# Two head blocks instead of one through ScalarE's accumulating exp, and a new hand-written order of steps, in a two-layer cross-attention kernel

## The chip, the cores and the metric

One Trainium2 chip, all 8 cores, no traffic between them. The metric is device time in microseconds of the slowest core, so what is worth something is what shortens the core that comes in last. Before the change: 101.78 us, the median of 3 runs (101.77 to 101.85).

## The reference

Two transformer layers on x of 4 x 256 tokens x 128, with a context of 4 x 64 x 96, all in fp32. Layer 0 has 16 heads of width 8 and biases everywhere, layer 1 has 16 heads of width 64 and a gated feed-forward.

```python
# layer 0
x = x + mha(ln1(x), ln1(x))              # self attention, 16 heads of 8
x = x + mha(ln2(x), context)             # cross attention, 64 keys
x = x + gelu(ln3(x) @ w1.T + b1) @ w2.T + b2
# layer 1
x = attn(ln(x, g1, b1), ln(x, g1, b1)) + x   # 16 heads of 64, 256 keys
x = attn(ln(x, g2, b2), context) + x         # 64 keys
h = ln(x, g3, b3) @ Wp + bp; a, gate = split(h)
x = (a * gelu(gate)) @ Wf + bf + x
```

Every attention is softmax(q k^T * scale) v, with the maximum of each row taken out.

## The kernel before

Two cores share a batch element. Each computes the whole of layer 0 and the keys and values of layer 1 for all 256 tokens (two tiles of 128, `QT`), and layer 1's queries, cross attention and feed-forward for its own 128 rows only.

The six phases are `sa0`, `ca0`, `ff0`, `sa1`, `ca1`, `ff1`; `pre` marks work that depends on weights and context alone. The order of all work is one list of steps, `ORDER` (L86 to L95). PE, ACT and DVE each walk the same list, and each issues its own part of every step, in that order, and waits by semaphores. So moving one word of the list moves an instruction on up to three in-order engines at once. POOL has its own fixed sequence by phase, the transfers are issued by SP and ACT at the start.

The 8 banks of PSUM are dealt out by `Banks` (L168) along the list: each step that needs a bank takes the one that comes free first by the list, and PE waits until the former user of it was read out (`free`). `released_at` says at which step that is: a `wo0` bank, for instance, is released only by the `up` of the next phase (the step that reads the residual and adds the bias row), and the bank of `k0` by the last `km`.

The steps that this case speaks of:

- `ln`, `nm`, `T`: mean and variance of a tile (DVE L837 to L841), the inverse root on POOL (L971), the normalised tile z (DVE L854), its transpose on PE (L364), and h with scale and shift (DVE L894).
- `up`: the residual plus a bias row into xb (DVE L887), which the closing product of the next phase adds by way of the identity (PE L351).
- `hot`: two products of 128x128 with 128x256 zeros on PE, into a bank that nobody reads (L546). They keep PE busy.
- `bs`, `k0`, `q0`, `v0`: biases, keys, queries and values of layer 0 (PE L372, L379, L385). ACT writes qd (L694), the values (L690) and, in three steps `km`, three of the four masked copies of the keys (L701); DVE writes the first one (L863). The `v0` product waits for the transfer of wv.
- `b0`, `c0`, `a0`, `pv0`, `o0`: scores by query (PE L396), whose maxima DVE takes (L867); scores by key (PE L407); the maxima subtracted from them on PE (L417), and the exp on ACT (L704); the product with the values (L429); the transpose back (L453) and the normalising on DVE (L825, L828).
- `oT`, `wo0`: transpose of the attention's output (PE L459, copied by ACT L729) and its closing product (PE L351 and L465).
- `ck0`: keys and values of the context for layer 0 (PE L471, L472; three ACT instructions, L734 to L739). `ck1`, `cv1`, `g1`, `vw`: the same for layer 1 (PE L479, L497, L489; ACT L746, L747, L753).
- `wt`: four transposes of layer 1's query and key weights (PE L575). ACT copies the banks of `wt` 0 and 2 (L765), DVE those of 1 and 3 (L927).
- `q0c`, `b2`, `c2`, `a2`, `pvc0`: cross attention of layer 0 (PE L504, ACT L756; PE L512, L521, L530; DVE L871; POOL L988; ACT L707; PE L440).
- `s1`: scores of four heads against 64 keys (PE L538). `nr`: their sums and inverses (DVE L918, L920), then the multiplication by the inverse, on POOL for blocks 0 to 2 (L994), on DVE for block 3 (L923). `pT`: transpose (PE L544), copied by ACT (L721). `pvc1`: product with the values (PE L656).
- `wp`, `w2` of `ff1`: the last feed-forward (PE L666, L566).

Cross attention of layer 1 treats its four head blocks in one of two ways. A block in `ACT_ROWS` costs DVE one reduction (the negated maximum, L906), and ACT four exps of 64 columns, each with the maximum as its bias and the sum as its accumulator (L714). Every other block costs DVE a maximum (L908), a subtraction (L910) and a sum (L918), and ACT one exp of 256 columns (L718).

```python
# ACT, a block in ACT_ROWS
for g in range(4):
    keys = slice(g * KEYS, (g + 1) * KEYS)
    ins = act.activation(pq[:, i, keys], ps[:, keys], ACT.Exp, bias=mxq[:, i, g:g + 1], accum_out=rsum[:, i, g:g + 1])
```

Of the kernel before, what the change touches and what calls it, by code (L numbers as in the profile page):

```python
# [40 lines left out]
SCALE0, SCALE1 = HD0 ** -0.5, HD1 ** -0.5  # L41
BANK = 512
RING = 8
ACT_ROWS = (0,)
DVE_WT = (1, 3)
DVE_K1 = (1, 3)
DVE_T1 = ()
# [36 lines left out]


ORDER = """  # L86
pre: hot sa0: ln ln nm nm pre: hot sa0: T T pre: bs sa0: k0 q0 km v0 km km b0 c0 v0 a0 a0 a0 a0 b0 pv0 b0 c0 a0 a0 a0
a0 o0 c0 a0 a0 a0 a0 b0 pv0 c0 a0 a0 a0 a0 o0 pv0 pv0 o0 pre: hot sa0: o0 ca0: ln pre: ck0 sa0: oT pre: hot sa0: oT
ca0: ln nm sa0: wo0 wo0 pre: ck1 ca0: nm T pre: wt ca0: T q0c q0c up b2 pre: cv1 ca0: c2 a2 a2 a2 a2 pvc0 pvc0 o0 o0
pre: hot ca0: up pre: wt ff0: ln ln ca0: oT pre: hot ca0: oT wo0 ff0: nm ca0: wo0 pre: vw ff0: nm T pre: hot ff0: T w1  # L90
w1 w1 up up sa1: ln ff0: w1 w2 sa1: ln nm nm pre: g1 wt sa1: T pre: wt sa1: T q1 v1 k1 k1 b1 b1 up k1 q1 v1 nr1 v1 k1
t1 nr1 b1 pv1 b1 t1 v1 wo1 nr1 t1 nr1 pv1 t1 pv1 pv1 wo1 ca1: ln nm up sa1: wo1 wo1 ca1: T s1 s1 s1 nr s1 nr pre: hot
hot ca1: nr pT pre: hot ca1: pvc1 pT pre: hot ca1: pT pT nr pvc1 ff1: ln ca1: pvc1 pvc1 pre: hot hot ff1: nm T pre:
hot hot ff1: up wp wp wp wp w2
"""  # L95


# [88 lines left out]
def build(nc, x_in, ctx_in, wa_in, wb_in, wc_in, wd_in, kv0_in, kv1_in, vec_in, rows_in, out):  # L186
# [9 lines left out]
    with ctx:  # L196
# [100 lines left out]
        def taken(step, k=0):  # L297

            s, n = banks.use[step, k]
            return bank_taken[s], n  # L300

        def rows_at(i):

            return 2 * (i + 1) - sum(k <= i for k in ACT_ROWS)

# [364 lines left out]
        def _(act):  # L670
# [14 lines left out]
            for step in SCHEDULE:  # L685
# [19 lines left out]
                elif kind == "a2":  # L705
                    ps, done = filled(("c2", ph, 0), i)
                    act.activation(probs[:, slot_of[(*step, 0)], :], ps[:], ACT.Exp, scale=SCALE0).then_inc(done, 1)  # L707
                elif kind == "s1" and i in ACT_ROWS:

# [92 lines left out]
        def _(dve):  # L802
# [31 lines left out]
            for step in SCHEDULE:  # L834
# [67 lines left out]
                elif kind == "s1":  # L902
                    ps, done = filled(step)
                    src = ps[:, 0:TOK].rearrange("p (h k) -> p h k", h=4)
                    if i in ACT_ROWS:
                        dve.tensor_reduce(mxq[:, i, :], src, AX_X, ALU.max, negate=True).then_inc(mxq_set, 1)  # L906
# [4 lines left out]
                elif kind == "nr":  # L911

                    p = pq[:, i, :].rearrange("p (h k) -> p h k", h=4)
                    if i in ACT_ROWS:
                        dve.wait_ge(*taken(("s1", ph, i)))
                    else:
                        dve.wait_ge(pq_set, i + 1 - sum(k < i for k in ACT_ROWS))
                        dve.tensor_reduce(rsum[:, i, :], p, AX_X, ALU.add).then_inc(row_step, 1)  # L918
# [144 lines left out]
```

## Time and profile before

| what | value |
|---|---|
| median of 3 runs | 101.78 us (101.77 to 101.85) |
| the profiled execution | 102.52 us |
| its span, slowest core (core 0) | 100.7 us |
| spans of its eight cores, 0 to 7 | 100.7, 99.0, 99.3, 99.1, 98.5, 98.8, 98.8, 98.8 us |
| PE busy | 86.9 us, 86% |
| DVE busy | 51.4 us, 51% |
| ACT busy | 53.2 us, 53% |
| chain that ended last | PE 62%, DVE 10%, ACT 8%, DMA 7% |

The span runs from the first to the last instruction on one core; 1.82 us of the profiled execution lie around it. All times in the rows are counted from the start of that core's own span. The profiled execution took 0.74 us longer than the median of the runs. An fp32 product shows as two records in the trace, a transpose or a product of rounded fp32 as one.

### The profile page before, as it was taken

Reading aid. Unit: us, or ns where it says so; the run is one execution under the profiler, and the core shown is the slowest. Engines: PE = TensorE matmul, PEld = TensorE weight load, DVE = VectorE, ACT = ScalarE, POOL = GpSimd, SP = SyncE. Lnnn points to the kernel's source line nnn. Section 1 sums busy time; section 2 is a strip of 40 time slices with the busy share of each in tenths; the row PEclk is TensorE's granted clock in tenths of the full one; section 3 lists DMA queues with packets and bytes.
Section 4 is the critical chain, followed back from the end, with each engine's and each line's share of the span. In section 5 each row is a group of like instructions: output and inputs, shape, how many; then the busy total and the mean of one; then the engine's idle time right before and its main releaser. Section 6 shows DMA issues by size and latency. Waiting matters only on the chain.

```text
span 100.7 us, 2037 instructions; the slowest of 8 cores (98.5 to 100.7 us)
## 1 busy us (share of the span) xinstructions
PE 86.9 (86%) x747; PEld 68.6 (68%) x747; DVE 51.4 (51%) x152; ACT 53.2 (53%) x134; POOL 14.0 (14%) x32
## 2 busy tenths in 40 slices
PE   4984899899999988997989999999999964688590
PEld 3752675577647857856969977768678853577590
DVE  5672725951813554504850661886695024982351
ACT  5004345178274271492949454499799610748050
POOL 4310060000001711800300400000000001150200
PEclk9999759999999999999999999999999999999999
DMA  1745699999930000000000000000000000000000
GB/s 51 52 57 133 192 303 346 303 334 366 346 149 0 0 3 0 10 0 0 0 0 7 0 0 0 0 0 0 7 0 0 0 0 0 7 0 0 0 0 26
DMA packets 5896, 6.78 MB, mean 67 GB/s; under 512 B 4640, under 2 KB 5248, under 8 KB 5504
## 3 DMA queue, kind: packets, MB, share of 16 engines
q1 hardware_dynamic: 3824, 6.60, 21.5%
q10 hardware_dynamic: 2064, 0.07, 1.1%
q8 instruction: 6, 0.10, 0.4%
q14 instruction: 2, 0.02, 0.1%
HBM read 6.60 MB, written 0.07 MB: 66 GB/s over the span
## 4 chain that ended last, share of the span: by engine, by line
PE 62%; DVE 10%; ACT 8%; DMA 7%; issue 6%; POOL 2%; SPq 1%; POOLq 1%; ACTq 0%
DMA wv<-wa_in 7%; PE bank L407 5%; PE bank L610 4%; PE bank L417 4%; PE bank L633 4%; PE bank L479 4%; PE bank L593 4%; PE bank L621 3%; PE bank L566 3%; PE bank L601 3%; DVE mx L867 2%; PE bank L396 2%; ACT probs L707 2%; ACT probs L704 2%; PE bank L429 2%
## 5 line engine op out<-in xcount | busy, mean ns | idle before, releaser
L867 DVE TENSOR_REDUCE mx<-bank 128x2 fp32r<-128x512 f32 x16 | 9.9, 685 | 8.5 <-PE bank L396 8.5
L971 POOL TENSOR_TENSOR rstd<-ve,minus_half 128x1 f32<-128x1 f32 x10 | 5.5, 556 | 44.2 <-DVE ve L841 44.0
L704 ACT ACTIVATE probs<-bank 128x512 f32<-128x512 f32 x16 | 8.3, 602 | 4.2 <-PE bank L417 4.1
L785 ACT ACTIVATE pr<-bank,mx 128x256 f32<-128x256 f32 x16 | 7.4, 486 | 2.8 <-DVE mx L935 2.8
L837 DVE BATCH_NORM_STATS2 stats<-bank 128x6 f32<-128x128 f32 x8 | 2.4, 295 | 12.5 <-PE bank L645 5.0
L550 PE MATMUL bank<-blank 128*128 128x256 f32 x30 | 6.3, 312 | 0.0
L407 PE MATMUL bank<-qd,km 32*128 32x256 f32 x64 | 5.5, 462 | 0.7 <-DVE mx L867 0.4
L679 ACT ACT_TABLE_LOAD x4 | 5.1, 1283 | 1.3 <-PEq L1057 1.3
L364 PE MATMUL bank<-ident,z 128*128 128x128 f32 x10 | 2.9, 298 | 3.3 <-DVE z L854 3.3
L825 DVE RECIPROCAL rden<-bank 128x8 f32<-128x8 f32 (+1 forms) x6 | 1.3, 223 | 8.6 <-PE bank L453 8.5
L935 DVE TENSOR_REDUCE mx<-bank 128x2 f32<-128x512 f32 x8 | 5.1, 685 | 1.2 <-PE bank L610 1.2
L417 PE MATMUL bank<-identr,mx 128*128 128x256 f32 x32 | 5.3, 311 | 0.0
L417 PEld LDWEIGHTS bank<-identr,mx 128*128 128x128 f32 x32 | 4.5, 211 | 1.0 <-issue 1.0
L407 PEld LDWEIGHTS bank<-qd,km 32*128 32x128 f32 x64 | 3.6, 213 | 2.1 <-issue 2.0
L356 PE MATMUL bank<-blank 128*128 128x512 f32 x9 | 3.7, 579 | 1.5 <-DVE blank L830 1.5
L429 PE MATMUL bank<-probs,v 128*32 128x256 f32 x64 | 4.3, 384 | 0.5 <-ACT probs L704 0.2
L944 DVE TENSOR_SCALAR pr<-pr,rden 128x256 f32<-128x256 f32 x16 | 4.6, 349 | 0.1
L550 PEld LDWEIGHTS bank<-blank 128*128 128x128 f32 x30 | 4.5, 194 | 0.1
L396 PE MATMUL bank<-km,qd 32*128 32x256 f32 x64 | 4.6, 400 | 0.0
L793 ACT ACTIVATE probs<-bank 128x512 f32<-128x512 f32 x8 | 4.5, 646 | 0.0
L621 PE MATMUL bank<-ident,pr 128*128 128x128 f32 x32 | 4.3, 278 | 0.1
L610 PE MATMUL bank<-k,q 64*128 64x256 f32 x32 | 4.3, 397 | 0.0
(145 smaller groups left out, 190.9 us busy)
## 6 DMA issues: line engine op xcount, KB each, us to landing
wd<-wd_in SPq DMA_DIRECT2D x1, 1792.0 KB, 20.7
kv<-kv_in SPq DMA_DIRECT2D x1, 1536.0 KB, 13.1
wc<-wc_in SPq DMA_DIRECT2D x1, 1536.0 KB, 18.1
wb<-wb_in SPq DMA_DIRECT2D x1, 704.0 KB, 9.3
rows<-rows_in SPq DMA_DIRECT2D x1, 384.0 KB, 6.9
x<-x_in SPq DMA_DIRECT2D x1, 128.0 KB, 2.6
kv<-kv_in SPq DMA_DIRECT2D x1, 96.0 KB, 3.6
wqd<-wa_in ACTq DMA_DIRECT2D x1, 64.0 KB, 4.0
```

Source lines behind the costliest of these rows:

```text
L396: ins = pe.matmul(ps[:, t * TOK:(t + 1) * TOK], qd[group(g), tile(t)], km[group(g), i, :], start=True, stop=True, tile_position=(R * g, 0))
L407: pe.matmul(ps[:, t * TOK:(t + 1) * TOK], km[group(g), i, tile(t)], qd[group(g), :], start=t == 0, stop=False, tile_position=(R * g, 0), s ...
L417: ins = pe.matmul(by_tile[:, :, t, :], mx0[:, t, 4 * g + n:4 * g + n + 1].broadcast_to([P, P]), identr[:].unsqueeze(1).broadcast_to([P, QT ...
L429: ins = pe.matmul(ps[R * g:R * g + R, 0:TOK], v32[:, k, 4 * g + i, :], probs[:, slot, k * TOK:(k + 1) * TOK], start=k == 0, stop=k == QT - ...
L550: pe.matmul(ps[:, 0:TOK], blank[:, 0:P], blank[:, 0:TOK], start=True, stop=True)
L610: ins = pe.matmul(ps[:, n * TOK:(n + 1) * TOK], q1[r, 2 * i + n, :], k1[r, 2 * i + n, :], start=True, stop=True, tile_position=(64 * g, 0))
L621: ins = pe.transpose(ps[:, tile(2 * g + t)], pr1[:, i % 3, 2 * k + g, tile(t)], ident[:])
L679: act.activation(unused[:, n:n + 1], unused[:, 4:5], func)
L704: act.activation(probs[:, slot_of[(*step, 0)], :], ps[:], ACT.Exp, scale=SCALE0).then_inc(done, 1)
L785: ins = act.activation(pr1[:, i % 3, 2 * n + g, :], ps[:, n * TOK:(n + 1) * TOK], ACT.Exp, bias=mx1[:, head:head + 1], accum_out=sum1[:, h ...
L867: dve.tensor_reduce(mx0[:, :, 4 * g + i], ps[:].rearrange("p (q k) -> p q k", q=QT), AX_X, ALU.max, negate=True).then_inc(done, 1)
L971: pool.tensor_tensor(rstd[:, i:i + 1], ve[:, i:i + 1], minus_half[:], ALU.pow).then_inc(rstd_set, 1)
```

## The change

Head block 2 of layer 1's cross attention joins block 0 in `ACT_ROWS`, and the list of steps is replaced. Both lists have the same steps, except that the new one has 18 `hot` instead of 15. Nothing else in the kernel changes; which step uses which bank follows from the list.

```diff
-ACT_ROWS = (0,)
+ACT_ROWS = (0, 2)
 ORDER = """
-pre: hot sa0: ln ln nm nm pre: hot sa0: T T pre: bs sa0: k0 q0 km v0 km km b0 c0 v0 a0 a0 a0 a0 b0 pv0 b0 c0 a0 a0 a0
-a0 o0 c0 a0 a0 a0 a0 b0 pv0 c0 a0 a0 a0 a0 o0 pv0 pv0 o0 pre: hot sa0: o0 ca0: ln pre: ck0 sa0: oT pre: hot sa0: oT
-ca0: ln nm sa0: wo0 wo0 pre: ck1 ca0: nm T pre: wt ca0: T q0c q0c up b2 pre: cv1 ca0: c2 a2 a2 a2 a2 pvc0 pvc0 o0 o0
-pre: hot ca0: up pre: wt ff0: ln ln ca0: oT pre: hot ca0: oT wo0 ff0: nm ca0: wo0 pre: vw ff0: nm T pre: hot ff0: T w1
-w1 w1 up up sa1: ln ff0: w1 w2 sa1: ln nm nm pre: g1 wt sa1: T pre: wt sa1: T q1 v1 k1 k1 b1 b1 up k1 q1 v1 nr1 v1 k1
-t1 nr1 b1 pv1 b1 t1 v1 wo1 nr1 t1 nr1 pv1 t1 pv1 pv1 wo1 ca1: ln nm up sa1: wo1 wo1 ca1: T s1 s1 s1 nr s1 nr pre: hot
-hot ca1: nr pT pre: hot ca1: pvc1 pT pre: hot ca1: pT pT nr pvc1 ff1: ln ca1: pvc1 pvc1 pre: hot hot ff1: nm T pre:
-hot hot ff1: up wp wp wp wp w2
+sa0: ln pre: hot sa0: ln nm nm T T pre: hot bs sa0: k0 q0 pre: hot sa0: v0 km km km b0 c0 a0 a0 a0 v0 a0 b0 pv0 b0 c0
+a0 o0 a0 a0 a0 c0 a0 a0 a0 a0 b0 pv0 c0 a0 a0 a0 a0 pre: ck0 sa0: o0 pv0 pv0 o0 pre: hot sa0: o0 pre: hot ca0: ln sa0:
+oT oT wo0 wo0 ca0: ln nm pre: ck1 ca0: nm T up T q0c pre: hot ca0: up q0c b2 pre: cv1 ca0: c2 a2 a2 a2 a2 pvc0 pvc0
+pre: wt ca0: o0 o0 pre: wt ca0: oT ff0: ln ca0: oT ff0: ln ca0: wo0 wo0 ff0: nm nm pre: vw ff0: T T up pre: wt ff0: up
+w1 sa1: ln ff0: w1 w1 w1 w2 pre: hot sa1: ln pre: g1 sa1: nm nm T pre: wt sa1: T v1 q1 up k1 k1 b1 b1 q1 v1 k1 nr1 nr1
+v1 k1 t1 b1 pv1 b1 t1 v1 wo1 nr1 t1 nr1 pv1 t1 pv1 pv1 wo1 ca1: ln sa1: wo1 wo1 pre: hot hot ca1: nm pre: hot hot ca1:
+T up s1 s1 s1 pre: hot ca1: nr s1 pT pre: hot ca1: nr pre: hot ca1: nr nr pvc1 pT pT pT ff1: ln ca1: pvc1 pvc1 pvc1
+pre: hot hot ff1: nm pre: hot ff1: T pre: hot ff1: wp up wp wp wp w2
 """
```

## Rows read from the trace of the kernel before

**Rows 1.** Cores: span and mean granted clock

```profile
core 0: 100.7 us, clock 0.983
...
core 2: 99.3 us, clock 0.983
```

**Rows 2.** Windows, core 0: stretch, length, engines busy (instructions), PEclk, DMA share, GB/s

```profile
11.20:14.60 3.40, 3.40 (x23) 2.75 (x24) 2.11 (x4) 0.54 (x2) 1.18 (x3) 0.50 0.99 290
```

**Rows 3.** Windows, core 2, the same stretch and one in ca1

```profile
11.20:14.60 3.40, 3.21 (x39) 2.38 (x39) 1.69 (x3) 2.30 (x5) 1.77 (x3) 1.00 0.97 295
83.00:86.30 3.30, 3.30 (x11) 2.68 (x10) 2.37 (x7) 1.91 (x10) 0.12 (x1) 0.50 0.02 5
```

**Rows 4.** Timeline, core 0, start of sa0, PE: start, length, what, [idle before]

```profile
9.27 0.46 PE L385 MATMUL bank<-wv,h 128*128 128x128 f32 x2 [1.30 <-DMA wv<-wa_in]
...
11.10 2.05 PE L407 MATMUL bank<-qd,km 32*128 32x256 f32 x16 [0.29 <-ACT km L701]
```

**Rows 5.** Timeline, core 0, the same stretch, ACT

```profile
9.94 1.02 ACT L701 ACTIVATE km<-bank,bkm,mask 128x256 f32<-128x256 f32 x2
```

**Rows 6.** Timeline, core 2, PE: start of sa0, then ca1

```profile
8.31 0.46 PE L385 MATMUL bank<-wv,h 128*128 128x128 f32 x2 [0.73 <-DMA wv<-wa_in]
...
10.14 1.15 PE L407 MATMUL bank<-qd,km 32*128 32x256 f32 x16 [0.30 <-ACT km L701]
...
82.56 3.40 PE L538 MATMUL bank<-g,h 128*128 128x256 f32 x8 [0.49 <-issue]
...
86.85 0.33 PE L544 MATMUL bank<-ident,pq 128*128 128x128 f32 x1 [0.20 <-POOL pq L994]
```

**Rows 7.** Timeline, core 1, PE: two zero steps ahead of the first transpose

```profile
5.46 1.05 PE L550 MATMUL bank<-blank 128*128 128x256 f32 x4
```

**Rows 8.** Timeline, core 0, end of sa0

```profile
29.47 1.07 PE L429 MATMUL bank<-probs,v 128*32 128x256 f32 x16 [0.24 <-ACT probs L704]
...
32.04 0.33 PE L459 MATMUL bank<-ident,on 128*128 128x128 f32 x1
...
32.40 0.23 ACT L739 ACTIVATE vb<-bank 64x64 f32<-64x64 f32 x1
...
32.65 0.62 ACT L729 ACTIVATE onT<-bank,vec 128x128 f32<-128x128 f32 x2
...
33.07 0.49 PE L465 MATMUL bank<-wb,onT 128*128 128x128 f32 x2
```

**Rows 9.** Timeline, core 0, start of ca0

```profile
37.05 0.60 ACT L765 ACTIVATE wq1t<-bank 128x512 f32<-128x512 f32 x1
37.55 0.62 ACT L756 ACTIVATE qc<-bank,vec 128x128 f32<-128x128 f32 x2
...
38.05 1.15 PE L512 MATMUL bank<-kx,qc 32*128 32x256 f32 x16 [0.72 <-ACT qc L756]
```

**Rows 10.** Timeline, core 0, start of sa1, DVE

```profile
57.92 0.35 DVE L854 SCALAR_TENSOR_TENSOR z<-bank,mv,rstd 128x128 f32<-128x128 f32 x1 [0.26 <-POOL rstd L971]
```

**Rows 11.** Timeline, core 0, ca1 from the scores to the last product

```profile
84.79 1.97 PE L538 MATMUL bank<-g,h 128*128 128x256 f32 x8 [0.49 <-issue]
...
86.02 0.32 ACT L714 ACTIVATE pq<-bank,mxq 128x64 f32<-128x64 f32 x1 [4.96 <-DVE mxq L906]
...
87.19 0.86 ACT L718 ACTIVATE pq<-less 128x256 f32<-128x256 f32 x2
...
88.43 0.44 PE L544 MATMUL bank<-ident,pq 128*128 128x128 f32 x2 [1.20 <-POOL pq L994]
...
88.91 0.38 ACT L721 ACTIVATE probs<-bank 128x256 f32<-128x256 f32 x1
...
89.43 0.39 DVE L918 TENSOR_REDUCE rsum<-pq 128x4 f32<-128x256 f32 x1
...
90.06 0.48 DVE L923 TENSOR_TENSOR pq<-pq,rrow 128x256 f32<-128x256 f32 x1
...
90.86 1.51 PE L656 MATMUL bank<-vw,probs 128*128 128x128 f32 x12
```

## The prediction

> **What bounds the kernel now.** I read the cores first, because the metric is the last core. Core 0 needs 100.7 us, core 2, the next, 99.3 [rows 1]. The granted clock by stretches says why: core 0 ran at 0.50 from 11.2 to 14.6 us, core 2 kept 1.00 there, and lost its clock later, in ca1 [rows 2, 3]. Two levels show, full (2.4 GHz) and half (1.2). Before it fell, core 0's PE had stood 1.30 us in front of the v0 product, which waits for the transfer of wv, and 0.29 in front of c0 [rows 4]; core 2's had stood 0.73 and 0.30 [rows 6]. Core 0's c0 takes 2.05 us where core 2's takes 1.15.
>
> The chain of waits and the timeline come next. PE carries most of the chain, so a step saves time where PE waits, or where PE works for nobody. Three places where it waits on another engine's queue matter here: c0 behind ACT's km [rows 4, 5], the end of sa0 behind ACT's onT [rows 8], and b2 behind ACT's qc, 0.72 us [rows 9]. In ca1, DVE hands over its last block at 90.54 and PE runs its last products from 90.86 [rows 11].
>
> **The change part by part** (times on core 0 unless said).
>
> *First steps.* One zero step moves from ahead of the two T to behind them. Core 1 ran its two zero steps in 1.05 us [rows 7], four products, so 0.21 apart at half clock, and its T queued behind them: there T, h, k0 and q0 come up to 0.43 us earlier. A core whose T waits for z gains nothing. The step now stands between T and bs, which k0 doesn't need, and is covered by DVE's h.
>
> *v0 ahead of km.* ACT took one km, then v0's copy, then two km; now all three km stand behind the copy, and behind v0, which can wait for wv. Two km take 1.02 us [rows 5], from 9.94, so 0.45 from start to start with the last one 0.57 long; a third behind the copy moves c0 from 11.10 to 11.55 where wv is late, by nothing where it is early. The new zero step between q0 and v0 costs PE about 0.24 at full clock (half of the 0.43 above, with a little for the switch); a late wv covers it, and otherwise b0's wait for ACT's qd. On core 2 part of the 0.45 is absorbed, since v0's second half (the v01 step) now stands three a0 later and the last a0 waits for DVE's maxima anyway: I take 0.2. So this term lies between -0.43 (core 1) and +0.45 (core 0, where the half clock leaves no slack). I take +0.1, nearer to core 2's row, as the median execution is 0.74 us shorter than the profiled one and so hardly carries core 0's full fall.
>
> *ck0 moved up, before the last a0 are used.* PE has a gap of 0.24 before the last pv0 [rows 8] and fills it with ck0, which is somewhat longer: +0.07. In return ACT's three instructions for ck0, which end at 32.63, no longer stand in front of onT, which begins at 32.65. The transpose that onT reads was done by 32.37 [rows 8], so onT can begin, some 0.04 behind it and 0.07 later for PE's new order, at 32.48, which is 0.17 earlier, and wo0's product with it. Term: -0.17. If PE's order costs more than I think it is nothing, and -0.24 if less.
>
> *wt out of the start of ca0.* This is the largest term. ACT works through kb, then wq1t of the first wt (37.05, 0.60 long), then the two qc from 37.55; b2 waits for qc [rows 9]. In the new list that wt comes after pvc0. qc0 can stand where wq1t stood, 0.50 earlier, and with the 0.17 from above b2 starts at 37.38 for 38.05. DVE puts xb0 ahead of h1 here, one tile operation of at most 0.35, as z in [rows 10]; the second qc, by my count, is done at 37.56, and b2's second half, half a microsecond behind the first (1.15 for both), just doesn't wait. The banks allow it: wo0's bank, which b2 now takes, is released by that same xb0. From b2 on PE, DVE, POOL and ACT follow one another as before, so all of it moves. The first wt lies in PE's wait before o0, its copy in ACT's idle time there; the third lies before w1, where PE waits for h1, and ACT's copy of it (0.60) ends just before the first gelu. If the slack is overrun, up to 0.1 is lost. Bounds of the term: 0 if b2 meets another wait at once, -0.60 if the whole copy counts.
>
> *Start of sa1.* The wt there leaves PE and a zero step comes in, a net 0.2 less. But the first product waits for h0, behind the second z, which waits for POOL at 57.92 [rows 10]. Term: -0.03. The other changes within sa1 swap neighbours on a PE that runs through: 0.
>
> *ca1.* Block 2 loses two DVE operations of 0.4 each and moves four exps with accumulators to ACT. The row on ACT: four take 86.02 to 87.19, 1.17 us, where one wide exp takes 0.43 [rows 11]. Now ACT's queue is: block 0 to 87.19, block 1 to 87.53 with the usual overlap of 0.1, block 2's four to 88.71, block 3's exp to 89.13. DVE's sum of block 3 then starts at 89.17, and the last multiplication 0.63 after it, as between 89.43 and 90.06 now: 89.80, a gain of 0.26. That gain doesn't arrive: pT of block 0 is copied by ACT behind block 3's exp, at 89.1 for 88.91, so its pvc starts some 0.2 later, then come the three pT in a row, and the copy of the first of them holds the second pvc to about 90.9, as now. Term: +0.05, between -0.26 (DVE's end decides) and +0.3 (the copy does, in full). The s1 of block 3 has a zero step ahead of it and is still done before DVE comes to it.
>
> By the Trainium skill ("ScalarE: Activation LUTs", section "What ACT_TABLE_LOAD costs") an exp with a pointer bias takes about 280 ns plus 0.833 ns for each column, less 93 ns of overlap; an estimate by that page is 0.24 us for each of the four, 0.96 in all, and the term would be about -0.15. The row shows 0.29 each with its read of the accumulator, so the trace doesn't agree and the sum goes by the row.
>
> *Zero steps of ca1 and ff1.* Four stand between wo1 and T, about 1 us in PE's wait for the last layer norm, which runs over DVE and POOL; the one ahead of wp replaces two that ended as h did. 0 at full clock.
>
> **Sum:** +0.1 - 0.17 - 0.50 - 0.03 + 0.05 = -0.55 us. The profiled execution took 102.52, 0.74 above the median of the runs; on its own core 0 the first term is +0.45, and it would give 102.3. Against the median, 101.78, I forecast **101.2**, own range 100.9 to 101.6.
>
> **The rivals.** A difference under 0.2% (0.2 us) can't be told from none.
>
> *The clock holds in ca1 (faster).* On core 2 the s1 products took 3.40 us for 1.97 [rows 6, 11]; from s1 to the first pT it is 4.29 for 3.64, a loss of 0.65, at 0.50 from 83.0 on [rows 3], after a wait for T in which PE had nothing. That wait now holds four zero steps. If the last core of an ordinary run is such a one, 0.3 to 0.65 come on top: 100.7. Against it: core 0, last here, kept its clock in ca1. Chance 0.2. The Trainium skill ("TensorE: Matmul & The Clock Gate", section "What's actually happening") says that the throttled state is the default and activity releases it; by that rule this rival happens on every core. The trace agrees so far as both falls follow waits.
>
> *The wt term is covered (no change).* b2 then waits for another input, such as qc1 behind DVE's xb0, or a later stage takes the time back. For it: DVE and PE both get a step in front of q0c1. Against it: by the count above qc1 is 0.2 or more ahead. Without the 0.50: 101.7. Chance 0.14.
>
> *The late km costs the clock (slower).* c0 starts up to 0.45 later, so PE stands longer before it, where today core 0 fell and core 2 didn't. Core 2 stood 1.03 us in all, core 0 1.59. With the change core 2 would stand 1.03 + 0.45 - 0.24 = 1.24. If the last core of an ordinary run passes from the one behaviour to the other, it pays 0.90 (c0 alone) to 1.4 (the difference of the spans), 1.15, beside 0.2 to 0.45 of delay and -0.65 of gains: +0.8, 102.6. It decides where PE comes to stand as core 0's did; by this count core 2's doesn't. Chance 0.12.
>
> That the change doesn't do what it says I exclude for block 2 (its exps read the same bank); the remaining 0.04 lies on either side.
>
> **How the numbers follow.** Forecast 0.5 (nearly all of it below 101.58), clock 0.2, no change 0.14, slower 0.12, rest 0.04. Faster: 0.48 + 0.2 + 0.02 = 0.70. Same: 0.02 + 0.14 = 0.16. Slower: 0.12 + 0.02 = 0.14. The range runs from 100.4 (clock, with ca1's best bound) to 101.9; it leaves out the slower rival and little else.
>
> **What would show it.** Right: no wq1t between kb and qc on ACT, b2 behind the first qc as now, and 0.6 to 0.7 less from c0 to b2's start and on to s1; onT directly behind the transpose; c0 directly behind three km in a row, later where wv is late; pT's first copy behind four exps and a wide one, and pvc ending about as long after s1 as now. Wrong: PE idle in front of b2 as long as before; a core at 0.50 from 11 to 15 us that comes in last by more than 1.5 us; ca1 shorter or longer by over 0.2; the last core being one whose s1 ran at half clock before.

## The result, and the profile after the change

The changed kernel takes **100.12 us**, the median of 4 runs (100.00 to 100.85), against 101.78 (101.77 to 101.85) before: a ratio of 0.985, with a 95% interval from 0.980 to 0.990. It is 1.66 us faster. I had forecast 101.2, some 0.6 us less than before, and a range that ended at 100.4, so the result lies outside it. Wherever a ratio with an interval is given, here and below, slow executions (over 1.5% longer than the fastest of the same kernel, or with one die over 1% longer than the other at a lower clock) are left out of it, while medians and ranges are of all runs.

The profiled execution took 100.06 us, with a span of 98.2. The cores and their mean granted clock, to be read against [rows 1]:

```profile
core 0: 98.1 us, clock 1.000
...
core 2: 98.2 us, clock 1.000
...
core 5: 97.5 us, clock 0.999
```

The other five lie between, all at 0.999 or 1.000. Before, five of eight cores had 0.983 in the profiled execution. The same two windows on core 2 as in [rows 3] (length, engines busy, PEclk, DMA share, GB/s):

```profile
11.20:14.60 3.40, 3.30 (x42) 2.37 (x34) 1.69 (x4) 2.17 (x5) 1.18 (x3) 1.00 0.97 299
83.00:86.30 3.30, 2.02 (x14) 1.55 (x13) 2.99 (x10) 2.89 (x18) 0.61 (x2) 1.00 0.00 0
```

The second is the one to look at: it stood at 0.50 before, with PE busy for all of its 3.30 us, and stands at 1.00 now, with PE busy for 2.02. PE's busy time over the whole span hardly differs (86.9 us in both), though there are three more zero steps. The page, engines and chain:

```profile
PE 86.9 (88%) x753; PEld 68.2 (69%) x753; DVE 50.7 (52%) x150; ACT 53.6 (55%) x141; POOL 14.0 (14%) x32
...
PE 66%; DVE 12%; issue 7%; ACT 7%; DMA 3%; POOL 2%; POOLq 1%; ACTq 0%; DVEq 0%
```

The timeline of core 2, after the change, with the lines that answer to [rows 4 to 6], [rows 8], [rows 9] and [rows 11], in order of time:

```profile
8.61 0.38 PE L385 MATMUL bank<-wv,h 128*128 128x128 f32 x2
...
9.20 1.47 ACT L701 ACTIVATE km<-bank,bkm,mask 128x256 f32<-128x256 f32 x3
...
10.82 1.15 PE L407 MATMUL bank<-qd,km 32*128 32x256 f32 x16 [0.51 <-ACT km L701]
...
30.26 0.44 PE L459 MATMUL bank<-ident,on 128*128 128x128 f32 x2 [0.33 <-DVE on L828]
...
30.63 0.62 ACT L729 ACTIVATE onT<-bank,vec 128x128 f32<-128x128 f32 x2 [1.42 <-PE bank L459]
...
31.05 0.49 PE L465 MATMUL bank<-wb,onT 128*128 128x128 f32 x2
...
34.52 0.48 PE L550 MATMUL bank<-blank 128*128 128x256 f32 x2
...
35.03 0.62 ACT L756 ACTIVATE qc<-bank,vec 128x128 f32<-128x128 f32 x2
...
35.55 1.15 PE L512 MATMUL bank<-kx,qc 32*128 32x256 f32 x16 [0.32 <-ACT qc L756]
...
79.31 1.20 PE L550 MATMUL bank<-blank 128*128 128x256 f32 x8
...
81.36 0.33 PE L364 MATMUL bank<-ident,z 128*128 128x128 f32 x1 [0.86 <-DVE z L854]
...
82.18 1.53 PE L538 MATMUL bank<-g,h 128*128 128x256 f32 x6 [0.49 <-issue]
...
85.66 0.44 PE L544 MATMUL bank<-ident,pq 128*128 128x128 f32 x2 [1.27 <-POOL pq L994]
...
86.35 0.41 ACT L721 ACTIVATE probs<-bank 128x256 f32<-128x256 f32 x1
...
87.19 0.57 DVE L923 TENSOR_TENSOR pq<-pq,rrow 128x256 f32<-128x256 f32 x1
...
88.22 1.60 PE L656 MATMUL bank<-vw,probs 128*128 128x128 f32 x12
```

What to see. ACT's onT waits for PE's transposes now (1.42 idle before it), no longer for ACT's own ck0 instructions. PE waits 0.32 us for qc in front of b2 where it waited 0.72 [rows 9]. In ca1, eight zero products fill 1.20 us ahead of the last layer norm's transpose; before, PE had nothing there for 1.81 us.

Step by step, from the start of a step on PE to the start of another, on cores whose clock stayed at 1.00 in that stretch, before and after:

| stretch | before | after | difference | predicted |
|---|---|---|---|---|
| v0 to the second b0 | 4.59 (wv late) to 4.98 (early) | 4.70 to 4.74 | +0.12 to -0.24 | 0 to +0.45 |
| start to the first T, core 1 | 6.32 | 5.77 | -0.55 | -0.43 |
| oT to ck1 | 1.80 | 1.56 | -0.24 | -0.17 |
| ck1 to b2 | 4.21 | 3.73 | -0.48 | -0.50 |
| w2 of ff0 to the first b1 | 8.85 | 8.75 | -0.10 | -0.03 |
| first s1 to the last of the four pvc1 | 6.98 | 7.04 | +0.06 | +0.05 |
| second b0 to w2 of ff1 | 81.72 to 81.79 | 80.93 to 81.07 | -0.65 to -0.86, middle -0.76 | -0.65 |

So the terms of the sum from the second b0 on were nearly right, and together they give 0.8 us of the 1.66. The other 0.9 is what the experiments had to find.

### The profile page after: what moved, and what is told of

Its sections match the earlier page's. It is cut to its first block, busy times and chain, and to the rows that moved or that the text cites. A ratio compares the mean times of both kernels' runs of the same rounds, so it can differ in the third digit from the quotient of the medians.

```text
span 98.2 us, 2055 instructions; the slowest of 8 cores (97.5 to 98.2 us)
## 1 busy us (share of the span) xinstructions
PE 86.9 (88%) x753; PEld 68.2 (69%) x753; DVE 50.7 (52%) x150; ACT 53.6 (55%) x141; POOL 14.0 (14%) x32
## 4 chain that ended last, share of the span: by engine, by line
PE 66%; DVE 12%; issue 7%; ACT 7%; DMA 3%; POOL 2%; POOLq 1%; ACTq 0%; DVEq 0%
PE bank L417 5%; PE bank L407 5%; PE bank L610 4%; PE bank L633 4%; PE bank L479 4%; PE bank L593 4%; DMA x<-x_in 3%; PE bank L621 3%; PE bank L566 3%; PE bank L429 3%; PE bank L601 3%; DVE mx L867 3%; PE bank L396 2%; ACT probs L707 2%; PE bank L666 2%
## 5 line engine op out<-in xcount | busy, mean ns | idle before, releaser
L550 PE MATMUL bank<-blank 128*128 128x256 f32 x36 | 7.3, 312 | 0.0
L550 PEld LDWEIGHTS bank<-blank 128*128 128x128 f32 x36 | 5.4, 194 | 0.2
L407 PE MATMUL bank<-qd,km 32*128 32x256 f32 x64 | 4.6, 399 | 0.9 <-ACT km L701 0.5
L714 ACT ACTIVATE pq<-bank,mxq 128x64 f32<-128x64 f32 x8 | 2.4, 320 | 5.0 <-DVE mxq L906 5.0
L407 PEld LDWEIGHTS bank<-qd,km 32*128 32x128 f32 x64 | 3.0, 184 | 2.2 <-issue 2.0
```

Of the source, the lines that this page charges most:

```text
L407: pe.matmul(ps[:, t * TOK:(t + 1) * TOK], km[group(g), i, tile(t)], qd[group(g), :], start=t == 0, stop=False, tile_position=(R * g, 0), s ...
L550: pe.matmul(ps[:, 0:TOK], blank[:, 0:P], blank[:, 0:TOK], start=True, stop=True)
```

## The experiments

Each kernel was timed in turns with the kernel before, on the same chip, with some 6 to 12 runs of its own. Three chips were used: one for the first four, one for the next four, one for the last four; the kernel before took 102.07, 101.81 and 101.60 us (medians) on them. Ratios are against those.

**Theories**, by numbers of this section (the expectations use letters of their own). (1) The kernel before loses at its first scores by key: the last core is one whose clock falls at c0, as core 0 in the profiled execution [rows 2, 4], and the new start avoids that. (2) It loses in ca1: the last core is one whose clock falls around s1 [rows 3, 6], and the four zero steps ahead of T avoid that. (3) The extra gain isn't the clock's but another order effect, such as the late wt or block 2.

### First group: one part of the change at a time, put into the kernel before

**A zero step between q0 and v0.**

```diff
-sa0: k0 q0 km v0 km km b0
+sa0: k0 q0 pre: hot sa0: km v0 km km b0
```

> The kernel before with one zero step more, on PE between q0 and v0. Theory A (the last core of ordinary runs loses its clock in c0, and this zero step fills the wait for wv that goes ahead of the fall): 0.7 to 1.3 us faster, no core at a mean clock of 0.983 from a fall before 20 us. Theory B (the gain comes from elsewhere): within 0.2 us, and a core may still stand at 0.50 from 11 to 15 us.

Measured: 101.93 us (101.36 to 102.49), ratio 1.000 (0.998 to 1.002). No gain. Its profile has no core at half clock at c0 and five cores at half clock somewhere between 82.9 and 88.1 us, ending between 99.0 and 100.0; the last of them, core 5, fell at 82.9, as its s1 began. Theory (1) gets no support: with the step or without it nothing is gained, and the last core in view falls in ca1. What the step would do on a core that falls at c0 isn't shown, as none did.

**The early zero step behind the two T.**

```diff
-pre: hot sa0: ln ln nm nm pre: hot sa0: T T pre: bs
+pre: hot sa0: ln ln nm nm T T pre: hot bs
```

> The kernel before with its second zero step moved from ahead of the two T of sa0 to behind them. Theory A (only the fall counts): within 0.2 us. Theory C (the last core of ordinary runs is one whose T queues behind the zero products at half clock): 0.4 us faster, as core 1's start of k0 moved by 0.6 us; k0 starts at 6.8 to 7.1 us on most cores where it was 7.4 on three.

Measured: 101.80 us (101.14 to 102.13), ratio 0.997 (0.994 to 0.999): at most a small gain, between 0.1 and 0.6 us. What it teaches is in its profile, where core 3 (100.1 us, clock 0.981) fell and core 0 (98.9, 0.999) did not, in the same stretch of the same kernel. Timelines of PE on both, the end of sa1 and ca1:

```profile
core 3 of [0, 1, 2, 3, 4, 5, 6, 7], span 100.1 us
...
82.34 0.33 PE L364 MATMUL bank<-ident,z 128*128 128x128 f32 x1 [1.81 <-DVE z L854]
83.17 3.42 PE L538 MATMUL bank<-g,h 128*128 128x256 f32 x8 [0.49 <-issue]
...
87.81 0.44 PE L544 MATMUL bank<-ident,pq 128*128 128x128 f32 x2 [0.76 <-POOL pq L994]
...
core 0 of [0, 1, 2, 3, 4, 5, 6, 7], span 98.9 us
...
82.15 0.33 PE L364 MATMUL bank<-ident,z 128*128 128x128 f32 x1 [1.81 <-DVE z L854]
82.97 1.96 PE L538 MATMUL bank<-g,h 128*128 128x256 f32 x8 [0.49 <-issue]
...
86.61 0.44 PE L544 MATMUL bank<-ident,pq 128*128 128x128 f32 x2 [1.21 <-POOL pq L994]
```

The windows of core 3 around the start of its fall (columns as above):

```profile
82.50:82.70 0.20, 0.17 (x1) 0.00 (x0) 0.00 (x0) 0.00 (x0) 0.00 (x0) 1.00 0.00 0
82.70:86.10 3.40, 2.93 (x7) 2.43 (x8) 1.59 (x4) 1.19 (x8) 0.00 (x0) 0.50 0.02 5
```

Both stood 1.81 us ahead of T. Core 3 then takes 4.64 us from s1 to the first pT, core 0 takes 3.64: the fall costs **1.00 us**. On core 3 the half clock begins at 82.7, ahead of s1, so DVE already gets its first scores late. On core 2 in the profile before it began at 82.9, in the middle of s1 (which began at 82.56), and the same distance was 4.29, a loss of 0.65 [rows 6]. In the profiles of the kernel before and of these first experiments the distance from s1 to pT is 4.64 or 4.65 us wherever the fall begins ahead of s1 or with it (four cores), 4.29 or 4.30 where it begins 0.4 behind (two), 3.90 and 3.92 at 0.8 behind (two), and 3.66 or less from 1.0 on. So the price goes by the moment, and I had seen only the cheaper kinds.

**The wt out of the start of ca0, alone.**

```diff
-ca0: nm T pre: wt ca0: T q0c q0c up b2 ... pvc0 pvc0 o0 o0
+ca0: nm T T q0c q0c up b2 ... pvc0 pvc0 pre: wt ca0: o0 o0
```

> The kernel before with the first wt moved from between the two T of ca0 to behind pvc0, nothing else. My term of 0.50 us: 0.4 to 0.5 us faster (about 101.3), b2 starting 0.50 us sooner after o0 of sa0 than in the kernel before. Rival (another wait takes its place): under 0.2 us.

Measured: **105.75 us** (103.94 to 106.19), ratio 1.038 (1.034 to 1.042, from two of the seven runs): 3.7 us slower, and in each of the seven at least one core has a mean clock between 0.91 and 0.934. On the undisturbed cores ck1 to b2 takes 3.73 us for 4.21, so the 0.48 of the term is there. But core 2 ends at 103.7, where cores 0 and 1 end at 98.0 and 98.3. Its window (columns as above) and its timeline from b2 on:

```profile
35.30:48.90 13.60, 13.60 (x83) 10.52 (x84) 2.48 (x4) 4.41 (x9) 2.41 (x4) 0.50 0.01 2
```

```profile
35.28 2.09 PE L512 MATMUL bank<-kx,qc 32*128 32x256 f32 x16 [0.33 <-ACT qc L756]
37.30 3.67 PE L479 MATMUL bank<-ct,kv 96*128 96x64 f32 x16
40.91 2.09 PE L521 MATMUL bank<-qc,kx 32*128 32x256 f32 x16
```

The same three steps take 1.15, 2.00 and 1.15 on core 1. PE was busy through all 13.60 us of the window and the clock stayed at 0.50; it costs this core 5.4 to 5.7 us. The largest term of my sum, taken alone, loses seven times what it gains.

**Four zero steps between wo1 and T of ca1.**

```diff
-sa1: wo1 wo1 ca1: T s1 s1 s1
+sa1: wo1 wo1 pre: hot hot hot hot ca1: T s1 s1 s1
```

> The kernel before with four zero steps more, between wo1 and T of ca1. Theory A (only the fall in c0 reaches the last core): within 0.2 us, though no core's s1 products run at half clock. Theory D (the fall in s1 reaches the last core of ordinary runs): 0.3 to 0.65 us faster.

Measured: 101.66 us (101.47 to 101.68), ratio 0.997 (0.995 to 0.999). No core of any run has a mean clock under 0.990 any more, and the profile shows none at half clock in ca1. The last of cores 0 to 3 ends at 99.0 (median of the runs) for 99.7. The gain on the whole chip is smaller, as cores 4 to 7 of this chip have a loss of their own, in the middle of sa1. Window on core 7:

```profile
67.20:71.20 4.00, 4.00 (x37) 3.08 (x37) 3.21 (x8) 2.95 (x8) 0.00 (x0) 0.81 0.01 4
```

Those cores end at 99.3 to 99.8. This is a third level, neither 0.50 nor 1.00, and it shows in all profiles of this chip on the same four cores. The experiments were therefore taken up again on another chip.

### Second group: parts taken out of the changed kernel

**The changed kernel as it is.**

> The changed kernel as it is, on the chip of the other runs of this group. Both theories: last core at 98.2 to 98.5, no stretch at half clock between 10 and 95 us on any core. Against the kernel before on the same chip 1.5 to 1.9 us faster.

Measured: 100.09 us (99.98 to 100.43), ratio 0.986 (0.983 to 0.989). No core of any run under 0.99. In the 17 runs of the kernel before on this chip, the last core's mean clock was 0.981 to 0.983 in 16, and one fall of 3.4 us is worth just that much of the mean; the seventeenth, in which the last core kept its clock, was the shortest, 100.95.

**Without the four zero steps ahead of T of ca1.**

```diff
-sa1: wo1 wo1 pre: hot hot ca1: nm pre: hot hot ca1: T up s1
+sa1: wo1 wo1 ca1: nm T up s1
```

> The changed kernel without the four zero steps between wo1 and T of ca1. Theory D (most of what I missed is the fall in s1, up to 1.0 us on a core where it begins ahead of s1): half clock in s1 on some cores of most runs, the last core 0.6 to 1.0 us later than in the changed kernel. Theory A (only the fall in c0 counts): within 0.2 us of it.

Measured: 101.24 us (100.73 to 101.84), ratio 0.996 (0.994 to 0.999), 1.15 us more than the changed kernel beside it. In the profiled execution seven of eight cores fall between 81.7 and 83.0. Core 1 of this kernel, timeline of PE:

```profile
81.95 0.33 PE L364 MATMUL bank<-ident,z 128*128 128x128 f32 x1 [1.81 <-DVE z L854]
82.77 2.90 PE L538 MATMUL bank<-g,h 128*128 128x256 f32 x6 [0.49 <-issue]
...
86.96 0.44 PE L544 MATMUL bank<-ident,pq 128*128 128x128 f32 x2 [0.34 <-POOL pq L994]
```

And core 1 of the changed kernel on this chip:

```profile
79.00 1.19 PE L550 MATMUL bank<-blank 128*128 128x256 f32 x8
81.05 0.33 PE L364 MATMUL bank<-ident,z 128*128 128x128 f32 x1 [0.86 <-DVE z L854]
81.87 1.53 PE L538 MATMUL bank<-g,h 128*128 128x256 f32 x6 [0.49 <-issue]
...
85.34 0.44 PE L544 MATMUL bank<-ident,pq 128*128 128x128 f32 x2 [1.27 <-POOL pq L994]
```

From the start of the last wo1 step to T it takes the same time in the kernels with and without the four steps (2.42 us by the traces of before and after), so they cost nothing; what the edit does begins at s1: 4.19 us to pT against 3.47, and 5.54 against 4.64 to the first products with the values. Core 7, which did not fall, has 3.48 without the zero steps too, and ends at 97.9. The zero steps are worth nothing to a core that would have kept its clock, and most of the 1.15 to the last one. Theory (2) holds.

**Without the zero step between the two q0c.**

```diff
-T up T q0c pre: hot ca0: up q0c b2
+T up T q0c up q0c b2
```

> The changed kernel without the zero step between the two q0c of ca0. Theory E (taking wt out opened a stand of PE ahead of b2 that lets the clock fall for 13.7 us, and this zero step keeps it): some cores fall at about 33 to 36 us and end 4 to 5.5 us later, the median run over 103 us. Rival F (the fall in the run with the wt moved alone had another cause): within 0.2 us of the changed kernel, b2 where it was.

Measured: **105.87 us** (100.64 to 105.95). In five of the six runs, all above 105, one to three cores have a mean clock of 0.933 or 0.934 and end at 103.4 to 104.2; in the sixth, at 100.64, none has. None of the six runs of the changed kernel beside it has such a core. By the medians of all runs it takes 1.040 times the kernel before; there is no interval for that. Cores of the profiled execution, then timelines of PE at b2 on core 6, which fell, and core 2, which did not:

```profile
core 2: 97.5 us, clock 1.000
...
core 6: 104.1 us, clock 0.934
```

```profile
core 6 of [0, 1, 2, 3, 4, 5, 6, 7], span 104.1 us
...
35.73 2.01 PE L512 MATMUL bank<-kx,qc 32*128 32x256 f32 x16 [0.32 <-ACT qc L756]
...
core 2 of [0, 1, 2, 3, 4, 5, 6, 7], span 97.5 us
...
34.90 1.15 PE L512 MATMUL bank<-kx,qc 32*128 32x256 f32 x16 [0.32 <-ACT qc L756]
```

The wait ahead of b2 is 0.32 in both. A single zero step, 0.48 us long with its overlap, which my prediction did not even mention, stands between this kernel and 5.8 us in five runs of six. It is what makes the late wt possible.

**Three edits only, on the kernel before:** four zero steps in ca1, the wt behind pvc0, a zero step between the two q0c.

```diff
-ca0: nm T pre: wt ca0: T q0c q0c up b2 ... pvc0 pvc0 o0 o0
+ca0: nm T T q0c pre: hot ca0: q0c up b2 ... pvc0 pvc0 pre: wt ca0: o0 o0
-sa1: wo1 wo1 ca1: T s1 s1 s1
+sa1: wo1 wo1 pre: hot hot hot hot ca1: T s1 s1 s1
```

> The kernel before with three edits: four zero steps ahead of T of ca1, the first wt behind pvc0, and a zero step between the two q0c. Theory E: 0.50 us less on every core than with the zero steps of ca1 alone, no fall at 35 us, on an undisturbed die the last core at 98.5 for 99.0. Rival F: cores at half clock from 35 us on in some runs.

Measured: 100.37 us (100.31 to 100.60), ratio 0.989 (0.986 to 0.991), no core at half clock. These three edits bring 1.44 of the changed kernel's 1.72 us on this chip.

### Third group: what is left

The changed kernel itself was not timed on the chip of this group. Whole times here go against the kernel before alone, and what is said against the changed kernel is read from the steps in the traces.

**The changed kernel with block 0 alone in `ACT_ROWS`.**

```diff
-ACT_ROWS = (0, 2)
+ACT_ROWS = (0,)
```

> The changed kernel with only head block 0 on ACT's accumulating exp. My term for block 2 was +0.05 with bounds -0.26 and +0.3: undone, the time from the first s1 to the end of pvc1 changes by less than 0.1 us and the median run by under 0.2 us. Rival G (DVE's freed 0.8 us count in the new order, where pT of block 0 stands earlier): undoing costs 0.2 to 0.5 us.

Measured: 100.10 us (99.89 to 101.03), ratio 0.989 (0.984 to 0.994). Its core 2, timeline of PE:

```profile
82.11 1.53 PE L538 MATMUL bank<-g,h 128*128 128x256 f32 x6 [0.49 <-issue]
...
85.75 0.44 PE L544 MATMUL bank<-ident,pq 128*128 128x128 f32 x2 [1.44 <-POOL pq L994]
...
88.19 1.51 PE L656 MATMUL bank<-vw,probs 128*128 128x128 f32 x12
```

The first pT comes 3.64 us after s1, for 3.48 with block 2 on ACT, and the distance to the last of the four pvc1 is 6.98 for 7.04. The edit that names the change is worth nothing, or costs these 0.06: with block 2 on ACT, DVE hands block 0 over 0.16 earlier, and the copy of pT on ACT, behind eight short exps and not four, takes it back. Note that the pvc group's start in the timelines (6.08 here, 6.04 above) is that of a merged group of twelve products; the 6.98 is counted to its last step.

**The three edits and ck0 moved up.**

```diff
-b0 pv0 c0 a0 a0 a0 a0 o0 pv0 pv0 o0 pre: hot sa0: o0 ca0: ln pre: ck0 sa0: oT
+b0 pv0 c0 a0 a0 a0 a0 pre: ck0 sa0: o0 pv0 pv0 o0 pre: hot sa0: o0 ca0: ln sa0: oT
```

> The kernel of the run with three edits (zero steps in ca1, wt behind pvc0, zero step in ca0) and ck0 moved up ahead of the last o0, pv0 pv0 of sa0 as in the new list. My term: 0.17 us less between the last a0 of sa0 and ck1, 0.24 if PE's order costs nothing; last core at 98.3 for 98.5. Rival: 0, since PE's own order eats what ACT gives.

Measured: 100.24 us (100.03 to 100.35), ratio 0.988 (0.984 to 0.992). oT to ck1 takes 1.56 us for 1.80, and the last pv0 comes 0.03 later on four cores (on the other four 0.17, which the kernel before shows on single cores too, as 14.51 for 14.35 us from the second b0). From the second b0 to w2 of ff1 it is 81.0 to 81.2 for 81.2 to 81.3 with the three edits alone. The whole time doesn't resolve this 0.2; the steps do.

**One km ahead of v0 again, in the changed kernel.**

```diff
-k0 q0 pre: hot sa0: v0 km km km b0
+k0 q0 pre: hot sa0: km v0 km km b0
```

> The changed kernel with one km ahead of v0 on ACT again, as before. My early term: on a core where wv is late c0 starts up to 0.45 us sooner after v0, the last core 0 to 0.2 us sooner, faster by 0 to 0.2 us. Rival: DVE's maxima decide when b1 comes, nothing changes beyond c0.

Measured: 100.10 us (99.85 to 100.43), ratio 0.987 (0.983 to 0.991). c0 comes 1.83 us after v0 where wv is late, for 2.21 to 2.29, but the second b0 only 0.12 earlier (4.59 for 4.71): what the late km delays is mostly made up by the following steps. That is the whole price of the new order of km and v0.

**The changed kernel without the zero step ahead of v0.**

```diff
-k0 q0 pre: hot sa0: v0 km km km b0
+k0 q0 v0 km km km b0
```

> The changed kernel without the zero step between q0 and v0. Theory A' (this step is what keeps the clock in c0): falls at 10 to 15 us on some cores in some runs, those cores 1 us or more later. Otherwise: within 0.1 us, v0 up to 0.24 us sooner where wv is early, and no such fall in any run.

Measured: 100.18 us (99.83 to 100.77), ratio 0.989 (0.984 to 0.993), and no core at half clock at c0. That step neither costs nor guards anything that six runs can show. None of these versions comes in below the changed kernel's times on the other two chips by more than the runs scatter, and I propose none.

## Why the prediction was wrong

**Where it failed: "Zero steps of ca1 and ff1 ... 0 at full clock", and the price and the chance of the rival that goes with it.** I gave "The clock holds in ca1" 0.3 to 0.65 us and a chance of 0.2, and argued against it that "core 0, last here, kept its clock in ca1". Two steps of that were wrong.

- The last core. The profiled execution was 0.74 us longer than the median, and its last core had a fall at c0 that no other profile shows. I took that fall out of the median, and then kept the profiled last core's good behaviour in ca1 for it. The last core of an ordinary run is one that falls in ca1. 16 of 17 runs on the second chip have a last core at 0.981 to 0.983; that mean alone tells of one fall and not of its place, as core 0 with its fall at c0 has 0.983 too. The place rests on the profiles of the first two experiments and of the changed kernel without its zero steps, in which the last core falls with s1 or ahead of it and ends at 100.0 or 100.1, and on the zero steps of ca1: in 55 runs of kernels that have them no core shows such a mean. The numbers for this stood in the table of the profile before: 101.78 less 1.82 around the span is 99.96, and no core but core 0 ended later than 99.3 there. I never asked what makes an ordinary core end at 100.0.
- The price. 0.65 was read on a core whose fall began within s1. When it begins ahead of s1, the distance from s1 to pT grows by 1.00 (4.64 for 3.64), and that core is the one that comes in last. With 1.00 and the other terms as measured, 101.81 less 1.00 less 0.76 is 100.05; the second chip showed 100.09.

**A condition that I missed.** The late wt was costed as an ACT copy in front of qc, rightly at -0.50 (-0.48 measured). But the wt is PE work too, four transposes between the T and the q0c. Taken out alone they leave a core that loses its clock for 13.6 us, and the kernel is 3.7 us slower than before. The term exists only because a zero step, for which the prediction had no sentence, came in at the same place. That the term came out within the whole list was luck in this: what made it possible stood nowhere in my reasoning. By itself, on the same reasoning, I expected about 101.3 for this move, and it was 105.75.

**The other steps.**
- *First steps and the km behind v0*, about +0.1: -0.55 at T on core 1, whose T queued behind a zero step (I had -0.43), nothing on a core such as 3, whose T now waits for z, +0.12 from the late km where wv is late, where I had up to +0.45. The delay of c0 itself is there (2.21 for 1.83), but most of it is absorbed before the second b0. The slower rival, that the late km costs the clock, did not happen: no core of the changed kernel, in any run, was at half clock at c0, with or without a zero step ahead of v0.
- *ck0*, -0.17: -0.24, in part since the earlier ck0 costs PE 0.03 and not 0.07.
- *Start of sa1*, -0.03: -0.10. I looked at what the first product waits for and not at the second T. Before, on core 2, PE had a wt between the second z (DVE, 55.69 to 56.04) and its transpose; after, that T comes as soon as PE is through with a wt put ahead of it. PE on core 2, before and after:

```profile
55.84 0.60 PE L575 MATMUL bank<-ident,wc 128*128 128x128 f32 x4
56.28 0.27 PE L364 MATMUL bank<-ident,z 128*128 128x128 f32 x1
```

```profile
55.37 0.60 PE L575 MATMUL bank<-ident,wc 128*128 128x128 f32 x4
55.82 0.33 PE L364 MATMUL bank<-ident,z 128*128 128x128 f32 x1
```

  With z at 55.41 after the change, T follows its start by 0.41 us for 0.59.
- *ca1, block 2 on ACT*, +0.05: +0.06, and by the mechanism given, with smaller parts: four exps more stand ahead of the copy of pT, which begins 4.17 us after s1 (86.35 less 82.18), for 4.12 [rows 11], where I had put it 0.2 later. DVE's last multiplication begins 5.01 us after s1 (87.19 less 82.18) for 5.27 (90.06 less 84.79), which is the 0.26 I had counted, and it doesn't arrive, as I had said.
- *No change because the wt term is covered*: did not happen, ck1 to b2 shortened by 0.48.

**What stays open.** Why core 0 fell at c0 in the one profiled execution of the kernel before; no other profile shows it, and no run tests what a zero step does to it. And which of several cores with the same wait falls, and when, is not explained by anything in the program: cores 0 and 3 above ran the same instructions after the same 1.81 us. All that can be said is that the zero steps of ca1 ended it in every run that had them. Nor is the wt in its old place a sure guard: three of the 54 runs of the kernel before in the experiments have cores at a mean clock of 0.950 to 0.966 that end at 101.8 to 103.1, more than a fall of 3.4 us takes. None of these was profiled, so the place is open. None of the 52 runs with the late wt and the zero step in ca0 has such a core.

## What to carry to other kernels

Before taking PE work out of a place, even a transpose that only costs another engine time, ask whether it stands next to a wait of PE and keeps the clock there, and put a zero product in its place: one of 0.5 us guarded 5.8 us here, in five runs of six. Read the spans and clocks of all cores in several runs before you decide what the last core suffers from. Subtract what lies around the span from the median and look for a core that ends there, and if the profiled execution has none, its chain is not the ordinary one. Price a clock fall by its earliest possible start, and add it to the likeliest case, not to a rival, when most runs have one.

## What the runs showed of the hardware that I had not expected

- **Falls of two lengths.** In ca1 a fall lasts 3.4 us; at b2 it lasts 13.6 to 13.7 us in each of three cases (35.3 to 49.0, 35.2 to 48.9, 35.9 to 49.5), though PE was busy for all of 13.60 us of one. The Trainium skill ("TensorE: Matmul & The Clock Gate", section "What's actually happening") says that activity releases the throttled state; the ca1 falls agree, and at b2, with PE busy throughout, it took four times as long. The work there begins with products of 32 rows and of 64 columns; but core 0's fall at c0 [rows 2, 4], which began in products of 32 rows too, lasted 3.4 us, and no run tried what the cause is.
- **A third level.** Beside 1.00 and 0.50, PEclk stood at 0.81 for 3.3 to 4.5 us from 66.2 to 67.8 us on, in the middle of sa1, on cores 4 to 7 of one chip in the profiles taken there, and on cores 0 and 1 of another in one profile. From the second b0 to w2 of ff1 such a core takes 0.5 us longer than its neighbours in one profile and 0.6 in another, as much as the largest term of my sum. The Trainium skill (the same page, section "Seeing it yourself") describes a current limiter that takes a whole die to 13/16 of the clock, 0.8125, once three of its cores run dense products, for as long as the load lasts. The level agrees; the extent doesn't: here it ended while PE stayed busy, and in one profile it took two cores of a die and left the other two at 1.00.
- **Zero products hold the clock even when they end early.** The eight in ca1 end 0.86 us before T, and no core fell behind them.
